# A sigmoid's scaling of one hidden half moved from ScalarE to GpSimd in a gated convolution block

**Profile.** One profiled execution on the slowest core, in us unless ns is written; L12 is line 12 of the kernel. 1 busy time (PEld: TensorE's weight loads), 2 busy tenths in 40 slices (PEclk: granted clock), 3 DMA queues, 4 the chain that ended last, 5 costly groups with the idle time before them and its releaser, 6 DMA issues.

```text
span 527.4 us, 8749 instructions; the slowest of 8 cores (520.9 to 527.4 us)
## 1 busy us (share of the span) xinstructions
PE 497.8 (94%) x2970; PEld 412.0 (78%) x2970; DVE 477.4 (91%) x490; ACT 422.9 (80%) x495; POOL 418.4 (79%) x201
## 2 busy tenths in 40 slices
PE   3867789999999999999999999999999999999997
PEld 3334678888888888888888888878877888888893
DVE  3577989999999999999999999989999899999993
ACT  2566798888988888888988888879887888888761
POOL 2358768988888889998898889799887979888630
PEclk9998899999999999999999999999999999999999
DMA  6154457776766677774566667887778567444444
GB/s 172 41 149 101 113 147 175 200 184 159 166 180 173 182 188 174 199 190 124 181 190 169 189 180 181 156 173 166 185 172 190 163 177 186 127 144 130 121 121 159
DMA packets 61735, 85.41 MB, mean 162 GB/s; under 512 B 15356, under 2 KB 48764, under 8 KB 61692
## 3 DMA queue, kind: packets, MB, share of 16 engines
q1 hardware_dynamic: 61692, 84.87, 62.6%
HBM read 33.73 MB, written 16.90 MB: 96 GB/s over the span
## 4 chain that ended last, share of the span: by engine, by line
PE 70%; POOL 11%; issue 4%; ACT 3%; DVE 0%; ACTq 0%; POOLq 0%
PE p_blk L882 27%; PE p_b L801 13%; PE p_a L801 12%; PE p_o L907 7%; PE p_o L910 7%; PE p_blk L814 2%; POOL xn L348 2%; POOL z_lo L379 2%; POOL xn_lo L355 2%; POOL yb_lo L363 2%; POOL s_lo L371 2%; ACT z_hi L516 2%; PE p_a L882 1%; ACT sig L451 1%; PE p_b L882 1%
## 5 line engine op out<-in xcount | busy, mean ns | idle before, releaser
L716 DVE SCALAR_TENSOR_TENSOR p_tap<-y,wdw,p_tap 128x1024 f32<-128x1024 f32 (+1 forms) x240 | 290.4, 1216 | 7.3 <-ACT p_tap L486 1.5
L882 PE MATMUL p_blk<-yb_hi,block_lo 128*128 128x256 f32 x488 | 138.4, 284 | 6.9 <-DVE ms_row L671 3.8
L882 PE MATMUL p_blk<-yb_hi,block_hi 128*128 128x256 f32 x488 | 137.7, 282 | 0.0
L882 PE MATMUL p_blk<-yb_lo,block_hi 128*128 128x256 f32 x488 | 137.5, 282 | 0.0
L379 POOL TENSOR_TENSOR z_lo<-z,z_hi 128x1024 fp32r<-128x1024 f32 x30 | 72.3, 2408 | 40.4 <-ACT z_hi L516 40.4
L882 PEld LDWEIGHTS p_blk<-yb_hi,block_lo 128*128 128x128 f32 x488 | 92.3, 189 | 14.9 <-issue 9.8
L443 ACT ACTIVATE sig<-p_b,bin_half 128x1024 f32<-128x1024 f32 (+1 forms) x66 | 72.6, 1100 | 35.4 <-PE p_b L801 35.4
L882 PEld LDWEIGHTS p_blk<-yb_hi,block_hi 128*128 128x128 f32 x488 | 92.4, 189 | 4.9
L882 PEld LDWEIGHTS p_blk<-yb_lo,block_hi 128*128 128x128 f32 x488 | 92.5, 190 | 0.0
L348 POOL TENSOR_TENSOR xn<-xr,rinv_b 128x1024 f32<-128x1024 f32 x30 | 72.4, 2413 | 20.3 <-DMA rinv_b<-rinv_dram 20.0
L363 POOL TENSOR_TENSOR yb_lo<-yb,yb_hi 128x1024 fp32r<-128x1024 f32 x33 | 72.9, 2208 | 15.0 <-ACT yb_hi L463 15.0
(11 more groups left out here) (115 smaller groups left out, 915.6 us busy)
## 6 DMA issues: line engine op xcount, KB each, us to landing
yb<-y SPq DMA_DIRECT2D x132, 128.0 KB, 3.2
xr<-x SPq DMA_DIRECT2D x32, 512.0 KB, 5.0
z<-zb SPq DMA_DIRECT2D x128, 128.0 KB, 3.4
rinv_b<-rinv_dram SPq DMA_DIRECT2D x31, 512.0 KB, 5.8
out<-xr SPq DMA_DIRECT2D x28, 512.0 KB, 3.6
out<-xr SPq DMA_DIRECT2D x8, 256.0 KB, 3.1
ms_sb<-ms_row SPq DMA_DIRECT2D x31, 4.0 KB
rinv_dram<-rinv SPq DMA_DIRECT2D x31, 4.0 KB, 2.8
```

Of the source, the lines that this page charges most:

```text
L716: last = nc.vector.scalar_tensor_tensor(out=after[:, r:r + n, :], in0=y1[:, at:at + n, kw:kw + T], scalar=wdw[:, kh * KW + kw:kh * KW + kw ...
L882: last = nc.tensor.matmul(conv_bank(n), w[:, g, dp, dj, :], v[:, (m + dp) % BLOCK_SLOTS, g, dj:dj + TB], start=i == 0, stop=i == len(todo) ...
```

**Starting point.**

| | before |
|---|---|
| time, median of 3 runs (lowest to highest) | 528.62 us (528.22 to 529.14) |
| profiled execution, slowest core: span | 527.4 us |
| spans of the 8 cores | 520.9 to 527.4 us |
| granted TensorE clock, median of each die | 0.993 and 0.992 |
| busy: TensorE matmuls | 497.8 us, 94% |
| busy: VectorE | 477.4 us, 91% |
| busy: ScalarE | 422.9 us, 80% |
| busy: GpSimd | 418.4 us, 79% |
| scaling of the tanh, both units, on ScalarE | 74.9 us in 66 instructions |
| VectorE waiting for p_o, 80 to 490 us | 12.5 us in 26 waits |

**Reference program.**

```python
y = x * rsqrt(mean(x * x, channels) + 1e-6) * g          # x: 4 x 128 x 128 x 512
ab = einsum('oc,bcft->boft', w_in, y) + b_in             # 512 hidden channels: a and b, 256 each
y = a * sigmoid(b)                                       # sigmoid(b) = 0.5 * tanh(b / 2) + 0.5
y = depthwise_conv3x3(y, w_dw) + b_dw                    # causal along T, padded by 1 along F
y = y * sigmoid(y)                                       # silu
out = x + einsum('co,boft->bcft', w_out, y) + b_out
```

**Patch.**

`half_up(m, 1)` leaves ScalarE for m from 2 on, and GpSimd has it as `half_up_1(m)`, the first instruction of its step. For the first two fronts, and for unit 0 throughout, it stays on ScalarE. The semaphore that told of both units is split into one for each.

```diff
-        tanh_ready, sig_ready = sem("tanh_ready"), sem("sig_ready")
+        tanh_ready, sig0_ready, sig1_ready = sem("tanh_ready"), sem("sig0_ready"), sem("sig1_ready")
...
+            def half_up_1(m):                                   # GpSimd
+                if not valid(m, FRONTS):
+                    return
+                s = sig[:, 1, halves_of(m)[0]:, :]
+                pool.wait_ge(tanh_ready, unit(m, 1) + 1)
+                nc.gpsimd.tensor_scalar(s, s, 0.5, 0.5, ALU.mult, ALU.add).then_inc(sig1_ready, 1)
...
             for s in range(1, FRONTS):                          # GpSimd
+                if s - 1 >= 2:
+                    half_up_1(s - 1)
                 s1_low(s - 4)
                 if s - 1 >= 2:
                     block_low(s - 1)
...
+            half_up_1(PAIRS)
             s1_low(PAIRS - 3)
...
-                nc.scalar.activation(s, s, ACT.Identity, bias=half[:, 0:1], scale=0.5).then_inc(sig_ready, 1)
+                nc.scalar.activation(s, s, ACT.Identity, bias=half[:, 0:1], scale=0.5
+                                     ).then_inc((sig0_ready, sig1_ready)[h], 1)
...
             for s in range(1, FRONTS):                          # ScalarE
-                if s - 1 >= 2:
-                    half_up(s - 1, 1)
                 silu_block(s - 4, 3)
...
-            half_up(PAIRS, 1)
             silu_block(PAIRS - 3, 3)
...
-                dve.wait_ge(sig_ready, unit(m, 0) + 1)          # gate0
+                dve.wait_ge(sig0_ready, m + 1)
...
-                dve.wait_ge(sig_ready, unit(m, 1) + 1)          # gate1
+                dve.wait_ge(sig1_ready, m + 1)
```

**Outcome.** New time over old: 1.0051, so slower.

| | before | after |
|---|---|---|
| time, median of 6 runs (lowest to highest) | 528.10 us (527.44 to 529.14) | 530.37 us (529.62 to 531.70) |
| ratio, 95% interval | | 1.0051 (1.0030 to 1.0072) |
| profiled execution, slowest core: span | 527.4 us | 528.0 us |
| busy: TensorE, VectorE | 497.8, 477.4 us | 499.5, 479.3 us |
| busy: ScalarE, GpSimd | 422.9, 418.4 us | 391.3, 449.8 us |

The change made the kernel slower by 0.51%, 2.3 us of the medians. ScalarE lost 32 us of work, GpSimd gained 31 us, and no instruction of any engine became more than about 1% longer on average (the longest matmul group went from 284 to 287 ns). The two profiled executions differ by only 0.6 us; the 2.3 us stand in the medians.

A forecast was written before the change was run, and what follows sets the result against it. The prediction took TensorE to bound the steady steps at 14.89 us each. It summed 0 there and 0 to -0.5 us at the start to a forecast of 528.7 us, range 527.2 to 533.0 us.

The forecast's parts named there:

- TensorE sets the steady steps, and ScalarE's saved time gains nothing: Mid-kernel, TensorE's chain holds matmuls alone at 14.89 us a step; ScalarE's 1.15 us less work a step gains 0.
- Start-up gains up to 0.5 us: Before about 69 us TensorE still waits; ScalarE's scaling stands ahead of a SiLU freeing a convolution bank, worth 0.5 us at most.
- The pass takes 1.0 to 1.4 us, not the 2.4 us of a two-input pass: GpSimd's new one-input pass over 128x1024 values was put at 1.0 to 1.4 us; two-input passes take 2.42 us.
- GpSimd has 1.73 us a step to spare, so the pass leaves it at 14.4 us: GpSimd's 47.7 us of waiting over 27.5 steps counted as spare: 14.89 - 1.73 + 1.2 = 14.4 us, under TensorE's 14.89.
- The gate of h=1 slips by 0.3 us, and VectorE's waits absorb it: Scaled values come at about 277.2 us, VectorE's gate started at 276.95; the some 0.3 us slip is about absorbed by p_o waits.
- The likeliest case is within 0.2%: Whole kernel's time changes by at most 0.2%, chance 0.53; 0.15 for faster and 0.32 for slower by over 0.2%.
- the upper end: If GpSimd's pass takes 1.8 us, gates and z_lo arrive late, losing near 2 to 6 us; range ends at 533.0 us.

**Why the prediction was right in its range and wrong in its likeliest case.**

The main cause: the pass used up GpSimd's margin. GpSimd's step runs through two ScalarE instructions: GpSimd makes the normalised x (`xn`), ScalarE its high part (`xn_hi`) and then the high part of unit 0's values (`z_hi`), and only then can GpSimd make `z_lo`. At its shortest this step went from 13.8 to 14.80 us, about 0.1 us below TensorE's 14.89 us. The transfers of the norm's factors (`rinv_b`) to GpSimd come late now and then. The kernel before caught up such delays at 1.1 us a step, except after the largest, and 19% of GpSimd's waiting for them reached TensorE (19.0 of 99.6 us, eight cores, 22 steps). In the changed kernel 88% did (11.5 of 13.1 us), and 82% on another chip (27.5 of 33.7 us).

- *TensorE sets the steady steps, and ScalarE's saved time gains nothing.* Right. With `z_hi` made ahead of `xn_hi` in both kernels, the kernel with the scaling moved had ratio 0.9990 and that without the move 0.9987 to the kernel before.
- *Start-up gains up to 0.5 us.* Not seen. VectorE's read of the sums of squares that comes with the first steady step started at 67.4 to 70.2 us over the eight cores before, and at 67.4 to 71.0 us after.
- *The pass takes 1.0 to 1.4 us, not the 2.4 us of a two-input pass.* Right: 1.06 us, and 1.02 us from its start to the next. The size was a guess that came out: it was put at half of a two-input pass, and the 0.29 us of a 128-column pass, read beside it, times eight would have given 2.3 us. "GPSIMD Engine Reference" of the Trainium skill, section 3.1, puts a body of up to two operations at 1.03 cycles an element and a two-input one at about 2.6, by which an estimate for 1,024 elements at its 1.2 GHz is 0.88 us and 2.2 us; the traces show 1.06 us, and 2.42 us for the two-input pass, so both are longer than by these figures, and the one-input pass is less than half of the other, as there.
- *GpSimd has 1.73 us a step to spare, so the pass leaves it at 14.4 us.* This step failed. The sum took all of GpSimd's waiting, 47.7 us in 27.5 steps, as spare, and 30.2 us of it were waits for z_hi. z_hi cannot come earlier than xn by GpSimd, then xn_hi and z_hi by ScalarE: 4.5 us after xn started, whereas xn and rinv take 4.0 us. About 0.5 us of wait a step belongs to the ring. The true margin could be read in the trace before: after a late transfer its steps from xn to xn went down to 13.74 to 13.79 us, depending on the core, and from 80 us on no lower. 14.89 - 13.76 = 1.1 us, less 1.02 us for the pass, leaves 0.1 us. A step of 14.4 us would have left 0.5 us.
- *The gate of h=1 slips by 0.3 us, and VectorE's waits absorb it.* Nearly right and of little weight: it waited 5.9 us in 18 waits on the slowest core after, up to 0.5 us, while VectorE's waits for p_o fell from 12.5 to 4.7 us; on a core where the transfers were hardly late (0.2 us in all) the gate waited 1.9 us in 7 waits, and TensorE lost 0.15 us. A pass of the same size on GpSimd with the gate left on time cost as much, ratio 1.0069 (1.0044 to 1.0094) beside 1.0061 (1.0031 to 1.0092) for the change on that chip, though in part for another reason: an extra wait of 0.16 us made its step 15.0 us, longer than TensorE's. That the slip is cheap holds only for small ones: with the scaling put behind the next SiLU on ScalarE in the kernel before, 1.7 us later, the kernel took 551.15 us, 4.6% more.
- *The likeliest case is within 0.2%.* Measured was 0.51% (0.30% to 0.72%) slower, which had a chance of 0.32; the time, 530.37 us, lies in the range of 527.2 to 533.0 us. That it does is in part luck: the upper end stood for a pass of 1.8 us or more, and the loss came with one of 1.06 us.

The strongest test of the cause is one swap: in the changed kernel, with z_hi made ahead of xn_hi on ScalarE and nothing else altered, GpSimd's shortest step is 14.2 us, and the time fell from 533.76 to 528.99 us on one chip, below the 529.87 us of the kernel before. The share of GpSimd's waiting that reached TensorE fell from 82% to 27%. Of those 4.8 us the swap by itself, in the kernel before, is worth 0.13% or 0.7 us on a quieter chip; how much on this one was not measured. The swap also takes z_hi out of the way from a late xn to the SiLU that TensorE waits for, and that part was not separated.

There is a second, smaller part. In the changed kernel SyncE's issue of the small transfer `rinv_dram`, which comes ahead of rinv_b, took 1.5 to 2.1 us in 10 of 208 cases, on cores 1 to 3, mostly four steps apart, and in 18 of 208 on another chip (1.2 to 2.3 us). In the kernel before it never took more than 0.7 us, and with the swap never more than 1.0 us. On cores 2 and 3 five of xn's waits follow such an issue, 3.9 of the 13.1 us. So the change makes some transfers late itself, and the missing margin makes them count; on core 1 three such issues led to no wait and no loss.

VectorE did not pay for its neighbour's new pass: its taps took 1,216 ns on average before and after. Section "Who interferes with whom" of "SBUF — State Buffer" in the Trainium skill has it that a VectorE instruction with at most one SBUF input outside the 2-port modes does not contend with GpSimd; the taps read y from SBUF and p_tap from PSUM, and the trace agrees.

Open: why rinv_b comes late otherwise, and why the issues above take longer. It comes late before and after, on some cores and chips more than on others, and the longest waits lie between 320 and 440 us.

**What to carry to other kernels.**

An engine's waits are not its spare time. Follow each wait back: if what it waits for was released by the same engine a little earlier, through another one, the wait is part of a ring, and the ring's length against the bottleneck's step counts. The shortest step after a disturbance is the place to read that length. A kernel with late transfers needs it clearly below the bottleneck's: here a margin of 1.1 us kept four fifths of the waiting from TensorE, and one of 0.1 us kept hardly any. Swapping two instructions of a middle engine can shorten the ring; here it took 0.5 us off and cost nothing.

**What the runs showed of the hardware.**

The issue of the small transfer rinv_dram on SyncE took 0.51 to 0.53 us in most steps, and 1.5 to 2.1 us in 10 of the 208 between 80 and 490 us of the changed kernel's eight cores. One of them, of 2.09 us, is that of the step whose xn came 1.18 us late (timeline of the DMA issues after, core 3):
```profile
257.09 0.51 SPq L235 DMA_DIRECT2D rinv_dram<-rinv  x1
...
272.16 2.09 SPq L235 DMA_DIRECT2D rinv_dram<-rinv  x1
```
What makes them longer is not known.

The same kernel before took 526.88 us on one chip and 529.87 us on another, so the loss from the change has to be read beside the kernel before on the same chip.
